# The image loop of an audio tower as a pipeline with a lag in images for every operation

## The chip, the cores and the metric

One core of a Trainium2 chip runs the whole program. The metric is device time in microseconds (us), the median of the runs. PE is the matrix engine (TensorE), DVE VectorE, ACT ScalarE, POOL GpSimd; SP issues the DMAs. Each engine works through its own list of instructions in order and waits at semaphores.

## The reference

For each of 64 images `x[b]` (256 x 64), three blocks run one after the other; the first two are the image loop.

```
x = relu(batchnorm(upsample2(enc)))                  # 64 channels x 512
for l in range(4):
    y1, y2 = split(conv1d(x, conv_ws[l], 5 taps))
    c = soft_sign(cond_ws[l] @ repeat(enc, 2) + cond_bs[l])
    x = sigmoid(y1) * (y2 + c) + x
h = out_w @ x + out_b                                # 80 tokens x 512
# attention over the 80 tokens, on layernorm(layernorm(h)) = xn
hid = xn @ W1.T                                      # 80 x 128
pair = relu(hid[i] - hid[j] + b1)                    # 80 x 80 x 128
sim = W3 @ relu(W2 @ pair + b2), diagonal 0
keys = the 8 largest sim of each row (a sparse mask)
h = h + layernorm(h) + softmax(q . k over keys) @ v @ Wout + bout
# then, over all 5120 tokens: 8 routed experts (2 of each token) and a shared one
```

The sigmoid is computed as (tanh(y/2) + 1) / 2, the soft sign as c / (1 + |c|).

## The kernel before

The function `tokens_and_attention` runs the image loop and `experts` the rest; both stand one after the other. Each engine has its own program in a block (`block.sync` for SP, `gpsimd`, `tensor`, `scalar`, `vector`), and each program is a `step` function that `schedule` calls per image `b`. In one step an engine does three things side by side: the convolution part of image `b` (`tok`), the pair part of image `b - 1` (`prs`) and the attention part of image `b - 2` (`att`). The order inside a step is written out by hand. `schedule` calls two steps alone, a loop of 31 turns with two steps each, and two steps at the end.

The state of the convolutions, `xs`, holds 64 channels twice, on partitions 0 to 63 and, shifted by one column, on 64 to 127, so that one matmul does two taps. `xc` holds the fifth tap's copy and the condition. A layer is: two matmuls from `xs` and one from `xc` into the PSUM bank Y (PE, lines 296 and 301), `gate`, a tanh, on ACT (442), two instructions of `conv_out` on DVE, the gated product (583) and the residual add (586), then on ACT `top_copy`, the copy of the new state to the upper half (448) and a shifted copy into `xc` (450). Y also takes the next image's upsampling (286), which ACT's two relus of line 430 write into `xs`.

The pair part has eight chunks of ten rows i (10 x 80 pairs): a difference on DVE (`diff`, 596), a relu with bias on ACT (`pair_relu`, 455), two matmuls into Z0 or Z1 (`chunk`, 325), a relu (462), and after every four chunks a product with W3 (`third`, 338). The chunks' differences and relus run as four single chunks and two doubles (4 and 5, 6 and 7). The similarities (`sim_rows`, line 520) go out to memory and come back transposed by DMA (lines 220 and 225), POOL clears the diagonal (261), DVE finds the eight largest (610, 613), the indices go out and come back to all partitions, and DVE makes a one-hot matrix `pick` with which PE gathers keys and values. DVE's last instruction of a step adds the output product to the residual (692, into `h1`).

```
                    pair_relu(4, 6)
                    gate(2)
                    top_copy(2)
                    relu(4)
                    pair_relu(6, 8)
```

are five lines of ACT's order.

Of the kernel before, what the change touches and what calls it, by code (L numbers as in the profile page):

```python
# [8 lines left out]
ALU = mybir.AluOpType  # L9
# [26 lines left out]
def tokens_and_attention(nc, t, later=()):  # L36
# [16 lines left out]
    with ExitStack() as ctx:  # L53
# [38 lines left out]
        xs = sb("xs", [128, PAD])  # L92
# [61 lines left out]
        up_done, cond_done, conv_done, tok_done = sem("up_done"), sem("cond_done"), sem("conv_done"), sem("tok_done")  # L154
        x_top, x_bot, xc_top, crep_done = sem("x_top"), sem("x_bot"), sem("xc_top"), sem("crep_done")
# [10 lines left out]
        at_chain, exp_in, exp_done, ao_done = sem("at_chain"), sem("exp_in"), sem("exp_done"), sem("ao_done")  # L166
# [6 lines left out]
        def schedule(eng, step, start):  # L173

            start(0, 0)
            step(0, 0, True, False, False)
            step(0, 1, True, True, False)
            with eng.Fori(1, B // 2) as n:  # L180
                step(n, 0, True, True, True)
                step(n, 1, True, True, True)
            step(B // 2, 0, False, True, True)
            step(B // 2, 1, False, False, True)
# [3 lines left out]
        def _(sp):  # L188
# [14 lines left out]
            def step(n, o, tok, prs, att):  # L203
                b = 2 * n + o
                if tok:

                    sp.wait_ge(up_done, b + 1)
                    sp.wait_ge(cond_done, b + 1)
                    src = t["xT"][b + 2] if isinstance(n, int) else t["xT"][bass.ds(b + 2, 1)].squeeze(0)
                    sp.dma_start(enc[0:CC, o % 2, :], src).then_inc(enc_in[o % 2], 16)  # L210
                if att:
                    a = b - 2
                    sp.wait_ge(idx_done, a + 1)
                    sp.dma_start(idx_d, idx[:, :]).then_inc(idx_out, 16)
                    sp.wait_ge(idx_out, 16 * a + 16)
                    sp.dma_start(idx_all[:, :, :], idx_d.partition_broadcast(S)).then_inc(idx_back, 16)
                if prs:
                    p = b - 1
                    sp.wait_ge(sim_rows_done, p + 1)
                    sp.dma_start(sim_d, sim_rows[:, :]).then_inc(sim_out, 16)  # L220
                    sp.wait_ge(sim_out, 16 * p + 16)
                    at_least(sp, sim_done, p)
                    for s in range(2):
                        for m in range(2):
                            sp.dma_start(sim_in[HALF * s:HALF * s + HALF, HALF * m:HALF * m + HALF],
                                         sim_d.rearrange("(g r) (i j) -> r g i j", g=4, i=CH)[2 * s + m]
                                         ).then_inc(sim_back, 16)
                if att:
                    sp.wait_ge(h1_done, a + 1)
                    dst = t["h1"][a] if isinstance(n, int) else t["h1"][bass.ds(a, 1)].squeeze(0)  # L230
                    sp.dma_start(dst, h1[:, :]).then_inc(h1_free, 16)
            schedule(sp, step, lambda n, o: None)
# [6 lines left out]
        def _(pool):  # L239
# [14 lines left out]
            def step(n, o, tok, prs, att):  # L254
                b, e = 2 * n + o, o % 2
                if att:
                    a = b - 2
                    pool.wait_ge(sim_back, 64 * a + 64)
                    if not tok:
                        pool.wait_ge(idx_done, a)  # L260
                    pool.tensor_tensor(sim[:, :], sim_in[:, :], off_diag[:, :], ALU.mult).then_inc(sim_done, 1)
                if tok:
                    pool.wait_ge(veps_done, 2 * b + 2)
                    pool.tensor_tensor(rstd[:, :], veps[:, :], minus_half[0:S, :].to_broadcast([S, 2]),  # L264
                                       ALU.pow).then_inc(rstd_done, 1)
            schedule(pool, step, lambda n, o: None)
# [3 lines left out]
        def _(pe):  # L270
# [3 lines left out]
            def start(n, o):  # L274

                b, e = 2 * n + o, o % 2
                pe.wait_ge(enc_in[e], 16 * (n + o // 2) + 16)
                for q in range(2):
                    mm = pe.matmul(C[:, q * T:q * T + T], cond_w[:, 128 * q:128 * q + 128], enc[:, e, :],
                                   start=True, stop=True)  # L280
                mm.then_inc(cond_done, 1)

            def upsample(n, o):
                e = o % 2
                for s in range(2):
                    mm = pe.matmul(Y[:, s * T:s * T + T], up_w[:, s, :], enc[0:CC, e, :], start=True, stop=True)
                mm.then_inc(up_done, 1)

            def layer(l, b, e, between=None):

                pe.wait_ge(x_top, 5 * b + l + 1)
                pe.wait_ge(x_bot, 5 * b + l + 1)
                if l == 0:
                    pe.wait_ge(xc_top, L * b + 1)
                for m in range(2):
                    pe.matmul(Y[:, 0:D], conv_w[:, l, m, :], xs[:, 2 * m:2 * m + D], start=(m == 0), stop=False)  # L296
                if between:
                    between()
                pe.wait_ge(xc_top, L * b + l + 1)
                pe.wait_ge(crep_done, L * b + l + 1)  # L300
                pe.matmul(Y[:, 0:D], conv_w[:, l, 2, :], xc[:, e, l, :], start=False,  # L301
                          stop=True).then_inc(conv_done, 1)

            def step(n, o, tok, prs, att):
                b, p, a = 2 * n + o, 2 * n + o - 1, 2 * n + o - 2
                e = o % 2

                def conv_layer(l):
                    if tok:
                        layer(l, b, e)  # L310

                def turn():

                    pe.wait_ge(xn_done, b + 1)
                    for k in range(KD):
                        mm = pe.transpose(X[:, S * k:S * k + S], xn[:, 128 * k:128 * k + 128], ident[0:S, 0:S])
                    mm.then_inc(xnT_psum, 1)

                def chunk(c):
                    if not prs:  # L320
                        return
                    pe.wait_ge(pair_done, NCH * p + c + 1)
                    at_least(pe, r2_done, NCH * p + c - 1)
                    for m in range(2):
                        mm = pe.matmul(Z[c % 2][PG * m:PG * m + PG, 0:CW], w2[:, :],  # L325
                                       pair[:, c, :, HALF * m:HALF * m + HALF],
                                       start=True, stop=True)
                    mm.then_inc(z_done, 1)

                def third(s):  # L330

                    if not prs:
                        return
# [1251 lines left out]
```

## Time and profile before

| | |
|---|---|
| runs, median of 3 | 3559.36 us (3549.56 to 3570.86) |
| profiled execution | 3542.47 us |
| its span, first to last instruction | 3539.5 us |
| mean granted clock of PE over the span | 0.945 |
| PE, DVE, ACT, POOL busy, share of the span | 89%, 63%, 56%, 10% |

The shares are averages over two stages with different limits; what the change can move lies in the image loop, the first 2198.4 us of the span. The granted clock is PE's clock as a share of its full speed: 1.00 is 2.4 GHz and 0.50 is 1.2 GHz.

### The profile page before, as it was taken

The page shows a single profiled execution, that of the slowest core. Times are in us where ns is not written, and L with a number is a line of the kernel's source. Part 1 is how long each engine was busy: PE and PEld are TensorE (multiplying, and loading weights), DVE is VectorE, ACT ScalarE, POOL GpSimd, SP SyncE. Part 2 cuts the span into 40 slices and gives each one's busy share as a digit, 9 for nine tenths or more (in the row PEclk, how much of TensorE's full clock was granted, in tenths as well). Part 3 has the DMA queues.
Part 4 walks back from the last instruction along what each step waited for, and adds up shares of the span by engine and source line. Part 5 has one row for each costly group of instructions (what it writes and reads, how often), then busy time and mean ns, then how long its engine had stood idle before and what let it go on. Part 6 is the DMA issues. An engine that isn't in the chain of part 4 may idle for free. (4 is left out here: it accounts for less than half of the span.)

```text
span 3539.5 us, 45425 instructions
## 1 busy us (share of the span) xinstructions
PE 3148.7 (89%) x13030; PEld 1764.5 (50%) x13031; DVE 2219.8 (63%) x3980; ACT 1985.3 (56%) x3227; POOL 341.9 (10%) x578
## 2 busy tenths in 40 slices
PE   5888888888888888888888886959999899999998
PEld 2333333333333333333333332955555578888886
DVE  4788777788788788888878875563332233344334
ACT  4888777788788888887888874203332211111111
POOL 0000000000000000000000000202222211112111
PEclk9999888999999999999999997559999999999999
DMA  4000000000000000000000001603433312113111
GB/s 131 21 20 17 23 15 23 17 20 23 20 18 23 20 20 20 23 20 17 23 20 17 23 20 45 210 10 127 133 128 107 111 65 104 60 60 109 68 60 48
DMA packets 105814, 180.55 MB, mean 51 GB/s; under 512 B 28954, under 2 KB 42603, under 8 KB 105260
## 3 DMA queue, kind: packets, MB, share of 16 engines
q1 hardware_dynamic: 92332, 135.96, 11.6%
q0 software_dynamic: 13440, 44.05, 3.8%
q8 instruction: 24, 0.39, 0.0%
q14 instruction: 18, 0.15, 0.0%
HBM read 112.17 MB, written 67.80 MB: 51 GB/s over the span
## 5 line engine op out<-in xcount | busy, mean ns | idle before, releaser
L296 PE MATMUL Y<-xs,conv_w 128*128 128x512 f32 x1028 | 537.8, 648 | 128.2 <-ACT xs L448 112.4
L325 PE MATMUL Z<-pair,w 128*64 128x400 f32 x2048 | 439.7, 529 | 91.3 <-ACT pair L455 91.3
L596 DVE TENSOR_TENSOR pair<-hT 128x800 f32<-128x800 f32 (+1 forms) x384 | 481.5, 1281 | 4.3 <-ACT hT L471 0.4
L455 ACT ACTIVATE pair<-pair,vectors 128x800 f32<-128x800 f32 (+1 forms) x384 | 445.9, 1177 | 1.9 <-DVE pair L596 0.4
L296 PEld LDWEIGHTS Y<-xs,conv_w 128*128 128x128 f32 x1028 | 183.8, 199 | 420.8 <-ACT xs L448 212.2
L1419 ACT ACTIVATE region<-ffn_GU 128x512 f32<-128x512 f32 x80 | 47.9, 599 | 534.9 <-PE ffn_GU L1367 485.6
L462 ACT ACTIVATE r<-Z,vectors 128x400 f32<-128x400 f32 x512 | 289.6, 590 | 43.1 <-PE Z L325 33.4
L325 PEld LDWEIGHTS Z<-pair,w 128*64 128x64 f32 x2048 | 113.9, 137 | 391.6 <-ACT pair L455 231.1
L1454 DVE TENSOR_TENSOR ffn_hid_lo<-region,ffn_hid_hi 128x512 fp32r<-128x512 f32 x80 | 55.4, 693 | 373.9 <-ACT ffn_hid_hi L1429 373.9
L301 PE MATMUL Y<-xc,conv_w 128*128 128x512 f32 x514 | 266.9, 601 | 0.0
L1188 PE MATMUL ffn_RGU<-region,ffn_x_T 128*128 x704 | 258.2, 489 | 1.5 <-ACT ffn_x_T L1212 1.5
L1365 PE MATMUL ffn_GU<-ffn_x_hi,ffn_w_hi 128*128 128x512 f32 x640 | 253.4, 396 | 1.4 <-DVE ffn_x_lo L1437 1.4
L1366 PE MATMUL ffn_GU<-ffn_x_lo,ffn_w_hi 128*128 128x512 f32 x640 | 253.7, 396 | 0.0
L1367 PE MATMUL ffn_GU<-ffn_x_hi,ffn_w_lo 128*128 128x512 f32 x640 | 253.4, 396 | 0.0
L583 DVE SCALAR_TENSOR_TENSOR gated<-th,Y 64x512 f32<-64x512 f32 x256 | 177.1, 692 | 105.8 <-ACT th L442 101.9
L448 ACT ACTIVATE xs<-xs 64x512 f32<-64x512 f32 x256 | 161.0, 629 | 141.9 <-DVE xs L586 138.8
L565 DVE RECIPROCAL cabs<-cabs 128x256 f32<-128x256 f32 x130 | 227.7, 1752 | 4.2
L692 DVE TENSOR_TENSOR h<-G,hx 80x512 f32<-80x512 f32 x64 | 44.0, 687 | 284.9 <-PE G L390 284.9
L442 ACT ACTIVATE th<-Y,gate_b 64x512 f32<-64x512 f32 x256 | 174.2, 680 | 59.1 <-PE Y L301 54.4
L264 POOL TENSOR_TENSOR rstd<-veps,minus_half 80x2 f32<-80x2 f32 x64 | 45.1, 704 | 1576.0 <-DVE veps L676 1576.0
L417 ACT ACTIVATE xc<-soft,vectors 64x512 f32<-64x512 f32 x259 | 186.1, 719 | 11.1 <-DVE soft L572 4.6
L1220 ACT ACTIVATE ffn_h_T<-ffn_RHP 96x256 f32<-96x256 f32 x88 | 33.4, 380 | 277.0 <-PE ffn_RHP L1177 277.0
(193 smaller groups left out, 5414.8 us busy)
## 6 DMA issues: line engine op xcount, KB each, us to landing
y_d<-ffn_y SPq DMA_DIRECT2D x88, 256.0 KB, 2.4
sim_d<-sim_rows SPq DMA_DIRECT2D x64, 200.0 KB, 1.9
idx_all<-idx_d SPq DMA_DIRECT2D x64, 200.0 KB, 2.5
h_d<-h SPq DMA_DIRECT2D x64, 160.0 KB, 2.0
ffn_h_in<-h_d SPq DMA_DIRECT2D x40, 256.0 KB, 2.8
xn_d<-ffn_xn SPq DMA_DIRECT2D x40, 256.0 KB, 2.1
region<-xn_d SPq DMA_DIRECT2D x10, 1024.0 KB, 9.4
region<-h_d SPq DMA_DIRECT2D x10, 1024.0 KB, 11.5
```

Of the source, the lines that this page charges most:

```text
L296: pe.matmul(Y[:, 0:D], conv_w[:, l, m, :], xs[:, 2 * m:2 * m + D], start=(m == 0), stop=False)
L301: pe.matmul(Y[:, 0:D], conv_w[:, l, 2, :], xc[:, e, l, :], start=False, stop=True).then_inc(conv_done, 1)
L325: mm = pe.matmul(Z[c % 2][PG * m:PG * m + PG, 0:CW], w2[:, :], pair[:, c, :, HALF * m:HALF * m + HALF], start=True, stop=True)
L417: act.activation(xc[CC:, e, l, :].rearrange("p (t s) -> p t s", s=2), soft[q, l // 2, :].unsqueeze(2).to_broadcast([CC, T, 2]), ACT.Identi ...
L455: act.activation(pair[:, lo:hi, :, :], pair[:, lo:hi, :, :], ACT.Relu, bias=b1).then_inc(pair_done, hi - lo)
L462: act.activation(r2[:, c, :], Z[c % 2][:, 0:CW], ACT.Relu, bias=b2).then_inc(r2_done, 1)
L565: dve.reciprocal(cabs[:, q], cabs[:, q]).then_inc(recip_done, 1)
L596: dve.tensor_tensor(pair[:, lo:hi, :, :].rearrange("p c i j -> p (c i) j"), hT[:, CH * lo:CH * hi].unsqueeze(2).to_broadcast(shape), hT[:, ...
L1188: mm = pe.matmul(GU[q][:, 0:2 * I], xT[:, q, k, :], eg_w[:, k, bass.ds(e, 1), :].squeeze(1), start=(k == 0), stop=(k == KD - 1))
L1365: pe.matmul(out, a_hi, b_hi, start=first, stop=False)
L1366: pe.matmul(out, a_hi, b_lo, start=False, stop=False)
L1367: return pe.matmul(out, a_lo, b_hi, start=False, stop=final)
```

## The change

Every operation becomes a function of its own with a lag in images: `image(n, o, lag)` gives the image `b = 2n + o - lag` that it works on in this step, the buffer, and whether there is such an image. A step on each engine is a list of such calls in a new order, and neighbours in it belong to images from `b + 3` to `b - 4`. `schedule` now has ten steps written out, a loop of 27 turns of two steps, and eight steps written out. `xs` gets two buffers, so an image's upsampled rows no longer overwrite the state of the image before. The differences and relus of chunks 4 to 7 are single, too. Several semaphores are split so that each operation waits for its own. The arithmetic is the same.

```diff
-        xs = sb("xs", [128, PAD])
+        xs = sb("xs", [128, 2, PAD])
...
+            for n in range(-2, 3):
+                for o in range(2):
+                    step(n, o)
+            with eng.Fori(3, B // 2 - 2) as n:
+                for o in range(2):
+                    step(n, o)
+            for n in range(B // 2 - 2, B // 2 + 2):
+                for o in range(2):
+                    step(n, o)
+
+        def image(n, o, lag):
...
+            b = 2 * n + o - lag
+            present = 0 <= b < B if isinstance(b, int) else True
+            return b, (o - lag) % 2, present
...
+                similarity_back(lag=2)
+                index_out(lag=2)
+                index_back(lag=2)
+                load_input(lag=-3)
+                similarity_out(lag=1)
+                store_h1(lag=3)
...
+                def conv(l, lag):
+                    b, e, present = image(n, o, lag)
+                    if present:
+                        if l == 0:
+                            pe.wait_ge(up_top_done, b + 1)
+                            pe.wait_ge(up_bot_done, b + 1)
+                        else:
+                            pe.wait_ge(x_top, L * b + l)
+                        for m in range(2):
+                            pe.matmul(Y[:, 0:D], conv_w[:, l, m, :], xs[:, e, 2 * m:2 * m + D], start=(m == 0), stop=False)
...
+                chunk(1, lag=1)
+                tokens(lag=0)
+                conv(0, lag=-1)
+                turn_ao(lag=3)
...
+                def up_top(lag):
+                    b, e, present = image(n, o, lag)
+                    if present:
+                        act.wait_ge(up_done, b + 1)
+                        at_least(act, tok_done, b - 1)
...
-                def pair_relu(lo, hi):
-                    if prs:
-                        act.wait_ge(diff_done, NCH * p + hi)
-                        act.activation(pair[:, lo:hi, :, :], pair[:, lo:hi, :, :], ACT.Relu,
-                                       bias=b1).then_inc(pair_done, hi - lo)
...
+                def pair_relu(c, lag):
+                    b, e, present = image(n, o, lag)
+                    if present:
+                        act.wait_ge(diff_done, NCH * b + c + 1)
+                        act.activation(pair[:, c, :, :], pair[:, c, :, :], ACT.Relu, bias=b1).then_inc(pair_done, 1)
...
+                top_copy(3, lag=-1)
+                similarity(lag=1)
+                up_top(lag=-2)
...
+                add_residual(lag=3)
+                top_eight(lag=2)
+                qkv_bias(lag=1)
```

**ACT, from the third layer's gate to its top copy.** Before, in the loop: `r<-Z` is a chunk's second relu, `pair<-pair` the pair relu of two chunks, `th` the gate, `xs<-xs` the top copy, `xc<-xs` the shifted copy. Rows of registers are the sequencer's.

```order
L462 ACTIVATE r<-Z,vectors 128x400 [waits w3_done,z_done] x2
L454 REGISTER_ALU
L455 ACTIVATE pair<-pair,vectors 128x1600 [waits diff_done]
L441 REGISTER_ALU
L442 ACTIVATE th<-Y,gate_b 64x512 [waits conv_done]
L447 REGISTER_ALU
L448 ACTIVATE xs<-xs 64x512 [waits x_bot]
L450 ACTIVATE xc<-xs 64x510
```

In the change `xnT<-X` is the affine part of the layernorm, `xc<-soft` the spread of a condition, and `hT<-X` the copy of the hidden rows.

```order
L519 ACTIVATE th<-Y,gate_b 64x512 [waits conv_done]
L547 ACTIVATE xnT<-X,vectors 128x80 [waits qkv_psum,xnT_psum]
L547 ACTIVATE xnT<-X,vectors 128x80 x3
L494 ACTIVATE xc<-soft,vectors 64x512
L526 ACTIVATE xs<-xs 64x512 [waits x_bot]
L33 REGISTER_ALU [waits hT_psum]
L556 ACTIVATE hT<-X 128x80 [waits diff_done]
L531 ACTIVATE xc<-xs 64x510
```

Between the gate and the top copy stood nothing; now four affine pieces of one image and a spread of another stand there, and the shifted copy no longer follows the top copy directly.

**DVE, around the last add, `h<-G,hx` (`h1`).** Before, it is the end of a step and the beginning of the next: the layernorm's result, two coefficients, the add, then the first layer's gated product.

```order
L682 TENSOR_SCALAR xn<-h,mv,rstd 80x512 [waits xnT_psum,rstd_done]
L685 TENSOR_SCALAR hx_scale<-rstd 80x1 [waits hx_done]
L686 TENSOR_SCALAR hx_shift<-rstd,mv 80x1
L692 TENSOR_TENSOR h<-G,hx 80x512 [waits h1_free,hx_done,wo_done]
L582 REGISTER_ALU
L583 SCALAR_TENSOR_TENSOR gated<-th,Y 64x512 [waits th_done]
```

In the change it stands behind a first layer's gated product and residual add, and the search for the eight largest (`top<-sim`) follows it.

```order
L694 SCALAR_TENSOR_TENSOR gated<-th,Y 64x512 [waits th_done]
L701 SCALAR_TENSOR_TENSOR xs<-gated,xs 64x512 [waits gated_done]
L848 TENSOR_TENSOR h<-G,hx 80x512 [waits h1_free,hx_done,wo_done]
L751 MEMSET turn 1x1 [waits sim_done]
L752 MAX top<-sim 80x8
L754 MEMSET turn 1x1 [waits top_done]
L755 MAX_INDEX idx<-top,sim 80x8
```

The add moved from behind its own step's layernorm to the middle of a step, and the search, which was between the third and fourth difference, now comes directly behind it.

**PE, from the last layer to the first of the next image.** Before: the last layer's third matmul (`Y<-xc`), two chunks (`Z<-pair`), the upsampling (`Y<-enc`), the tokens product (`C<-xs`).

```order
L301 MATMUL Y<-xc,conv_w 128x512
L322 REGISTER_ALU
L325 MATMUL Z<-pair,w 64x400 x2
L322 REGISTER_ALU
L325 MATMUL Z<-pair,w 64x400 x2
L286 MATMUL Y<-enc,up_w 128x256 x2
L375 REGISTER_ALU
L376 REGISTER_ALU
L377 MATMUL C<-xs,tok_w 80x512
L322 REGISTER_ALU
L325 MATMUL Z<-pair,w 64x400 x2
```

In the change the two products with W3 (`W<-r`) of an earlier image and a chunk stand between the last layer and the upsampling, and the first layer's matmuls of the next image (`Y<-xs`) follow the tokens product.

```order
L414 MATMUL W<-r,w 32x400 x4
L399 ISA
L33 REGISTER_ALU
L402 MATMUL Z<-pair,w 64x400 x2
L414 MATMUL W<-r,w 32x400 x4
L33 REGISTER_ALU
L332 MATMUL Y<-enc,up_w 128x256 x2
L399 REGISTER_ALU
L402 MATMUL Z<-pair,w 64x400 x2
L362 REGISTER_ALU
L363 MATMUL C<-xs,tok_w 80x512
L344 MATMUL Y<-xs,conv_w 128x512 x2
```

So more of other images' work lies between the last convolution and the upsampling, and one chunk and the tokens product between the upsampling and the next image's first convolution.

## Rows read from the trace of the kernel before

**Rows 1.** Windows, a steady period last: us; PE, PEld, DVE, ACT, POOL busy; clock

```profile
129.80:2198.40 2068.60, 1786.41 (x7476) 783.26 (x7475) 1632.02 (x2786) 1646.78 (x2582) 88.99 (x124) 0.96 0.06 20
2198.40:3539.50 1341.10, 1273.00 (x5268) 943.23 (x5268) 522.77 (x1084) 264.89 (x531) 248.64 (x441) 0.92 0.28 94
1198.95:1231.22 32.27, 27.91 (x124) 12.32 (x122) 26.45 (x46) 26.77 (x43) 1.52 (x2) 1.00 0.07 21
```

**Rows 2.** Line 442, the gates: duration ns, first and last start

```profile
L442 ACT ACTIVATE th<-Y,gate_b x256: 680/680/682, 29.5 to 2139.3; 64x512 f32<-64x512 f32 x128
```

**Rows 3.** Waits of ACT in two periods: us, times, longest

```profile
ACT xs L448 <- DVE xs L586: 4.3, 4, 1.8
ACT prob L498 <- DVE score L644: 1.5, 2, 0.8
ACT th L442 <- PE Y L301: 1.2, 2, 0.6
ACT hT L471 <- PE X L345: 1.1, 2, 0.6
ACT h L508 <- PE C L377: 1.0, 2, 0.5
```

**Rows 4.** Waits of DVE in the same two periods

```profile
DVE h L692 <- PE G L390: 7.5, 2, 3.7
DVE gated L583 <- ACT th L442: 2.1, 4, 0.6
```

**Rows 5.** Waits of PE in the same two periods

```profile
PE Y L296 <- ACT xs L448: 3.3, 2, 1.7
PE Z L325 <- ACT pair L455: 2.8, 4, 1.0
```

**Rows 6.** Windows before and at a fall of PE's clock

```profile
1153.00:1156.40 3.40, 2.39 (x10) 0.88 (x6) 2.87 (x6) 2.83 (x5) 0.00 (x0) 1.00 0.00 0
1156.40:1163.20 6.80, 6.80 (x20) 2.50 (x20) 3.31 (x12) 3.93 (x7) 0.69 (x1) 0.50 0.00 0
```

**Rows 7.** Timelines of PE, DVE and ACT through one layer: start us, us

```profile
1210.13 1.98 PE L296 MATMUL Y<-xs,conv_w 128*128 128x512 f32 x4
1211.95 1.02 PE L301 MATMUL Y<-xc,conv_w 128*128 128x512 f32 x2
...
1214.07 0.69 DVE L583 SCALAR_TENSOR_TENSOR gated<-th,Y 64x512 f32<-64x512 f32 x1
1214.79 0.69 DVE L586 SCALAR_TENSOR_TENSOR xs<-gated,xs 64x512 f32<-64x512 f32 x1
...
1213.07 0.68 ACT L442 ACTIVATE th<-Y,gate_b 64x512 f32<-64x512 f32 x1
1215.52 0.63 ACT L448 ACTIVATE xs<-xs 64x512 f32<-64x512 f32 x1 [1.76 <-DVE xs L586]
1216.05 0.61 ACT L450 ACTIVATE xc<-xs 64x510 f32<-64x510 f32 x1
```

**Rows 8.** Timelines of PE and ACT at the upsampling

```profile
1221.46 1.13 PE L286 MATMUL Y<-enc,up_w 64*128 64x256 f32 x4 [0.69 <-DVE gated L583]
...
1225.36 1.56 ACT L430 ACTIVATE xs<-Y,up_shift,up_scale 64x512 f32<-64x512 f32 x2
```

**Rows 9.** Lines by form in two periods, ACT and DVE: busy us, mean ns

```profile
L455 ACT ACTIVATE pair<-pair,vectors 128x800 f32<-128x800 f32 x8 | 7.4, 954 | 0.1
L455 ACT ACTIVATE pair<-pair,vectors 128x1600 f32<-128x1600 f32 x4 | 6.5, 1622 | 0.0
...
L596 DVE TENSOR_TENSOR pair<-hT 128x800 f32<-128x800 f32 x8 | 7.8, 1021 | 0.1
L596 DVE TENSOR_TENSOR pair<-hT 128x1600 f32<-128x1600 f32 x4 | 7.3, 1819 | 0.1
```

**Rows 10.** Timelines of ACT and POOL, similarities out and back

```profile
1227.20 0.59 ACT L520 ACTIVATE sim_rows<-W,vectors 128x400 f32<-128x400 f32 x1
...
1233.64 0.95 POOL L261 TENSOR_TENSOR sim<-sim_in,off_diag 80x80 f32<-80x80 f32 x1 [6.90 <-DMA sim_in<-sim_d]
```

More of the change, by code:

```diff
@@ L289, in layer @@
[L289 to L302, printed above, removed]
@@ L402, in _ @@
+            schedule(pe, step)
         @block.scalar
@@ L529, in first, with top_copy @@
-            def first(n, o):
-                absolute(n, o)
-                condition(n, o, range(L - 1))
-                for part in ("top", "bottom", "fifth"):
-                    upsampled(n, o, part)
-            schedule(act, step, first)
+                def top_copy(l, lag):
+                    b, e, present = image(n, o, lag)
+                    if present:
+                        act.wait_ge(x_bot, L * b + l + 1)
+                        act.activation(xs[0:CC, e, 2:2 + D], xs[CC:, e, 1:1 + D], ACT.Copy).then_inc(x_top, 1)
@@ new lines, in affine @@
+                def affine(lag):
+                    b, e, present = image(n, o, lag)
+                    if present:
+                        act.wait_ge(xnT_psum, b + 1)
+                        at_least(act, qkv_psum, b)
+                        for k in range(KD):
+                            ins = act.activation(xnT[:, k, :], X[:, S * k:S * k + S], ACT.Identity,
+                                                 bias=beta[:, k:k + 1], scale=gamma[:, k:k + 1])
+                        ins.then_inc(xnT_done, 1)
@@ new lines, in ao_copy @@
+                def ao_copy(lag):
+                    b, e, present = image(n, o, lag)
+                    if present:
+                        act.wait_ge(aoT_psum, b + 1)
+                        at_least(act, wo_done, b)
+                        act.activation(aoT[0:KQ, :], G[0:KQ, 1, 0:S], ACT.Copy).then_inc(aoT_done, 1)
+                gate(0, lag=-1)
+                relu(1, lag=1)
+                pair_relu(4, lag=1)
+                top_copy(0, lag=-1)
+                relu(2, lag=1)
@@ new lines, in step @@
+                residual(lag=1)
+                shifted_copy(1, lag=-1)
+                token_bias(lag=0)
+                spread(2, lag=-1)
+                gate(1, lag=-1)
+                pair_relu(5, lag=1)
+                relu(3, lag=1)
+                top_copy(1, lag=-1)
+                absolute(lag=-2)
+                shifted_copy(2, lag=-1)
+                relu(4, lag=1)
+                pair_relu(6, lag=1)
+                pair_relu(7, lag=1)
+                gate(2, lag=-1)
+                affine(lag=0)
```

864 lines of the change are left out of this document (476 added, 388 removed).

## The prediction

> **What bounds the kernel now.** I read the windows by stage first. The image loop takes about 2200 of 3539.5 us, the expert part after it 1341.1 [rows 1], and the diff touches only the loop. The tanh gates of the convolution layers, four to an image, run from 29.5 to 2139.3 us [rows 2]; from one image's first gate to its last is some 21 us (an estimate, two thirds of a period), so 63 periods share 2089 us: 33.15 us each on average. The steady period in the third row of [rows 1] is 32.27 us. In it ACT is busy 26.77 us, DVE 26.45, PE 27.91 (its records are pipelined, so the true need is less). No engine is full: each is idle some 4 to 6 us per image.
>
> The waits over two periods say why. DVE waits 7.5 us in two pieces for the output product before its last instruction, `h1`, and 2.1 for gates [rows 4]; ACT waits 4.3 for the residual add before its top copy, 1.5 for the scores, 1.2 for the convolution, 1.1 and 1.0 more [rows 3]; PE waits 3.3 for the top copy and 2.8 for the pair relus [rows 5]. These are waits of in-order queues on each other at different moments of one image: while ACT stands at `top_copy`, relus of ready pairs are queued behind it. So the order bounds the loop, not one engine.
>
> The gap between 33.15 and 32.27 is TensorE's clock. It fell to 0.50 (1.2 GHz) for 6.80 us after a stretch in which PE was busy 2.39 of 3.40 us [rows 6], where it waits 0.69 us for the last gated product before `upsample` [rows 8] and again behind it. Over 63 periods this is 63 x 0.88 = 55 us.
>
> **The change, part by part.**
>
> *Order.* The first order fence shows ACT: between `gate` and `top_copy` of one layer there was nothing, so ACT waited 1.76 us for two DVE instructions [rows 7]; now four `affine` pieces and a `spread` stand there. The second shows DVE: `add_residual` (line 692 before) was the step's last, right behind the layernorm it follows; its product is now issued in the next step and the add stands between two other things. The third shows PE: `upsample` used to stand after two chunks and now has third(0), chunk, third(1) between it and the last convolution. With waits gone, an image takes as long as the fullest queue. I add the three up.
>
> ACT: 32.27 less its waits. The five rows of [rows 3] come to 9.1 us in two periods, 4.55 each, which leaves 27.72; busy time alone is 26.77. The gaps of a full queue remain and small waits are not in the five rows: I take 27.35. To this the change adds two instructions: the relus of chunks 4 to 7 are four of 800 in place of two of 1600. Alone that is 2 x (2 x 954 - 1622) = 572 ns, in a chain that overlaps less; I take 0.5 (bounds 0.35 and 0.57) [rows 9]. The shifted copy used to follow the top copy directly and started 0.53 us behind it, though the copy takes 0.63 [rows 7]; three such neighbours an image are parted: 0.3. Sum 28.15 us, bounds 27.5 and 29.0.
>
> DVE: 32.27 less 4.8 is 27.47, busy 26.45; I take 27.0. The differences of chunks 4 to 7 as four singles cost 2 x (2 x 1021 - 1819) = 446 ns at the mean of the singles [rows 9]: 27.45.
>
> PE: 32.27 less 3.05 (the two rows of [rows 5]) is at most 29.2 and its busy 27.91 counts tails of matmuls that others hide; each group of [rows 7] ends 0.1 to 0.2 us after the next could begin, so its need is nearer 26. Its work does not change.
>
> So ACT becomes the bound, with 28.15 us, and DVE stands 0.7 below it.
>
> The Trainium skill, page Perfetto Trace Analysis, section Optimizing Scalar/DVE Operations, speaks against the split: an operation pays a fixed cost, about 93 ns on ScalarE and 60 on VectorE from SBUF, so that larger operations help where the engine is saturated, which is what ACT becomes. By its figures two more instructions cost 0.19 us of ACT an image in place of the 0.5 taken above, and the time would be some 20 us lower (an estimate from that page). No run of this case yet shows which holds in a full queue.
>
> *The loop through Y.* One PSUM bank, Y, carries all four layers, and the change leaves this chain as it is. From [rows 7], one layer: matmuls 1210.13 to the end at 1212.97, 2.84; gate 0.68, gated product 0.69, residual add 0.69, top copy 0.63; five hand-overs of 0.03 to 0.05: 5.7 us. Three of these, then the last layer up to its gated product (4.4), then upsampling 1.13 and its two relus 1.56 with hand-overs [rows 8]: 17.1 + 4.4 + 2.8 = 24.3 us. The two `xs` buffers take the tokens product out of this loop (upsampled rows no longer overwrite the state it reads); before, the relus had to wait for it. 24.3 is below 28.15: the loop has 3.85 us to lose per image.
>
> *The round trip of the similarities.* `similarity` ends on ACT at 1227.79, and POOL ends `off_diagonal` at 1234.59: 6.8 us through SP and four DMAs [rows 10]. In the new DVE order `top_eight` waits for it. The shortest way from the same `similarity` to `top_eight` is: two upsample relus 1.56, convolution 2.84, gate 0.68, gated 0.69, residual 0.69, `add_residual` 0.69, hand-overs 0.25: 7.4 us. It fits, with 0.6 to spare; DVE's instructions behind it (`qkv_bias`, two differences, the moments) are what a late DMA would hold. SP's own order moves `similarity_back` ahead of the index DMAs and `similarity_out` behind the input load; both waits in front (`up_done`, `idx_done`) are for earlier images, so I cost this at nothing, under the 0.6. Two waits are new on ACT. `up_top` waits for the tokens product of two images earlier, long done. `hidden_copy` waits for the last of the image before's eight differences, as there is one `hT`; queued behind it is the shifted copy of the third layer, for which PE's last convolution waits. DVE makes that difference before its `moments`, some ten ACT instructions earlier, so I cost it at nothing; late by x, it adds x to the loop through Y, which has 3.85 us to lose.
>
> *Small waits left.* With 28.15 on ACT and instructions of 0.6 to 0.95 us that meet across queues, not all will meet exactly. Bounds are 0 and the 1.05 us by which one late instruction of each layer would add (4 x about a quarter of a microsecond; the nearest row is the 0.69 us before `upsample` in [rows 8], once an image); I take 0.45. **Period 28.6 us.**
>
> *The clock.* PE does the same work in 28.6 in place of 32.27 us, and its wait before `upsample` is covered by other matmuls, so I take no drops. If they stay, 55 us.
>
> *Ends.* The prologue of five double steps holds only what is present, so the first image's chain is as long as before. At the end, what follows the last gate was 59.1 us (2139.3 to 2198.4) for two steps; now it is spread over three, whose orders hold each other up: +15 us (bounds 0 and half of 59, 30).
>
> **Sum.** 63 x (33.15 - 28.6) = 287 us gained, of which 55 from the clock, 15 lost at the end: 3539.5 - 272 = 3267.5 us of span; with the 3.0 us that lay around the span, 3270. The profiled execution (3542.47) is 0.5% below the median of the runs (3559.36); as the drops that make runs differ should go, I leave 3270 as the median.
>
> **The rivals.**
>
> A. *The loop through Y stays the bound.* Of its 24.3 us, 14 hand-overs go to ACT or DVE queues that are full. An arriving instruction finds another in progress; half of a mean 0.8 us is 0.4, and 14 x 0.4 = 5.6: period 29.9, 3270 + 63 x 1.3 = 3352 us. For it: every order on ACT has a chunk's relu (0.95) close to a gate. Against it: queues that repeat each period settle on an order in which most arrivals are early.
>
> B. *The clock still drops* as often as before: 3270 + 55 = 3325 us. For it: `upsample` and `tokens` remain side by side, and the first convolution behind them waits for the upsample relus (1.56 us, in which PE has only one chunk and `tokens` to do). Against: the longest idle stretch gets shorter.
>
> C. *The other side: the round trip decides.* DVE is held at `top_eight` for all that it exceeds 7.4 us, and ACT, which needs DVE's differences, with it. To be slower than 33.15 it must last 7.4 + 4.55 = 11.95 us, 5.2 more than [rows 10] show; at 13 us the period is 34.2 and the time 3270 + 63 x 5.6 = 3623. For it: SP issues four pieces one after the other behind other waits. Against: the same DMAs took 6.8 us.
>
> D. *The orders do not mesh*, and ACT keeps about half of its waits: 28.15 + 2.3 = 30.45 and more, near 31: 3270 + 63 x 2.4 = 3421 us.
>
> **How the numbers follow.** Forecast 0.59, A 0.20, B 0.12, D 0.04, C 0.03, no measurable change 0.02. What a measurement of this kernel can tell from no change is about 0.5%, 18 us; all cases but C lie far below 3541, so faster 0.95, same 0.02, slower 0.03. The range: its low end is ACT at 27.8 with no small waits and nothing lost at the end, 3539.5 - 63 x 5.35 + 3 = 3205, of which I take 3215; its upper end takes in B and most of A: 3370.
>
> **What would show it.** Right: one period near 28.6 in the windows, ACT busy over 95% of it with no wait over 0.5 us, `add_residual` and `top_copy` without their 3.7 and 1.8 us; pair relus at 0.95 each; granted clock 1.00 through the loop; the expert part unchanged near 1341. Wrong: PE waiting over 0.7 us for top copies in each layer while ACT is busy (A); stretches at 0.50 (B); DVE idle before `top_eight` for the DMA (C); ACT idle more than 2 us an image (D).

## The result, and the profile after

The changed kernel took 3265.31 us (median of 4 runs, 3264.23 to 3271.96), the kernel before, run beside it, 3554.46: a ratio of 0.919, 95% interval 0.917 to 0.922. That is 289 us less; 3270 was forecast, 3215 to 3370 as its range. The profiled execution's span is 3263.7 us, 275.8 below that of before.

Two groups of lines say where the time went: the gates and the last adds (line, engine, operation, count, duration min/median/max in ns, first and last start).

```profile
L519 ACT ACTIVATE th<-Y,gate_b x256: 663/681/683, 27.7 to 1848.5; 64x512 f32<-64x512 f32 x128
L848 DVE TENSOR_TENSOR h<-G,hx x64: 685/687/690, 145.6 to 1921.9; 80x512 f32<-80x512 f32 x64
```

From first gate to last are 1820.8 us; [rows 2] have 2109.8. That is 289.0 us gained. From the last gate to the end of the loop (1922.6) are 74.1 us; before, 59.1: 15.0 lost. The first gate is 1.8 us earlier. 289.0 - 15.0 + 1.8 = 275.8.

The windows (us; PE, PEld, DVE, ACT, POOL busy; clock; DMA share; GB/s) of the loop, of one period and of the expert part answer to [rows 1]:

```profile
78.40:1863.60 1785.20, 1763.88 (x7516) 754.95 (x7516) 1616.84 (x2916) 1698.80 (x2741) 65.52 (x125) 1.00 0.08 23
1002.60:1031.17 28.57, 28.38 (x123) 12.18 (x122) 26.08 (x48) 27.23 (x45) 1.04 (x2) 1.00 0.08 23
1922.60:3263.70 1341.10, 1272.27 (x5268) 942.86 (x5268) 522.94 (x1084) 265.41 (x531) 248.72 (x441) 0.92 0.28 94
```

The reader is to see three things: the period is 28.57 us with ACT busy for 27.23 of it (95%), the clock stays at 1.00 through the whole loop, and the expert part is unchanged.

The waits in two periods (us, times, longest), which answer to [rows 3 to 5]; PE has no row here any more:

```profile
DVE gated L694 <- ACT th L519: 3.6, 6, 1.0
ACT th L519 <- PE Y L354: 1.0, 4, 0.3
ACT hT L556 <- PE X L382: 0.5, 2, 0.3
```

The waits for `top_copy` (4.3 us), `h1` (7.5) and the pair relus are gone, as the forecast had them. One layer on ACT shows how: between its gate and the top copy, where ACT once stood idle for 1.76 us [rows 7], stand the affine pieces and a spread.

```profile
1012.91 0.68 ACT L519 ACTIVATE th<-Y,gate_b 64x512 f32<-64x512 f32 x1 [0.29 <-PE Y L354]
1013.62 1.35 ACT L547 ACTIVATE xnT<-X,vectors 128x80 f32<-128x80 f32 x4
1014.99 0.72 ACT L494 ACTIVATE xc<-soft,vectors 64x512 f32<-64x512 f32 x1
1015.73 0.63 ACT L526 ACTIVATE xs<-xs 64x512 f32<-64x512 f32 x1
```

The differences and pair relus by form in two periods (busy us, mean ns), to be held against [rows 9]:

```profile
L744 DVE TENSOR_TENSOR pair<-hT 128x800 f32<-128x800 f32 x16 | 15.1, 981 | 0.1
L570 ACT ACTIVATE pair<-pair,vectors 128x800 f32<-128x800 f32 x16 | 14.9, 955 | 0.2
```

DVE spends 15.1 us on them as before (7.8 + 7.3): its split costs no busy time. ACT spends 14.9 in place of 13.9: 0.5 us an image, as priced.

### The profile page after: what moved, and what is told of

It is laid out like the page before. It is cut to its first block and busy times, and to the rows that moved or that the text cites. A ratio compares the mean times of both kernels' runs of the same rounds, so it can differ in the third digit from the quotient of the medians.

```text
span 3263.7 us, 44866 instructions
## 1 busy us (share of the span) xinstructions
PE 3114.8 (95%) x13012; PEld 1733.9 (53%) x13013; DVE 2197.0 (67%) x4104; ACT 2008.9 (62%) x3348; POOL 317.3 (10%) x578
## 5 line engine op out<-in xcount | busy, mean ns | idle before, releaser
L344 PE MATMUL Y<-xs,conv_w 128*128 128x512 f32 x1024 | 514.5, 625 | 31.1 <-ACT xs L526 15.5
L744 DVE TENSOR_TENSOR pair<-hT 128x800 f32<-128x800 f32 x512 | 482.0, 981 | 7.1 <-ACT hT L556 5.2
L570 ACT ACTIVATE pair<-pair,vectors 128x800 f32<-128x800 f32 x512 | 476.6, 955 | 5.3 <-DVE pair L744 0.5
L344 PEld LDWEIGHTS Y<-xs,conv_w 128*128 128x128 f32 x1024 | 175.9, 191 | 277.4 <-issue 176.3
L577 ACT ACTIVATE r<-Z,vectors 128x400 f32<-128x400 f32 x512 | 300.9, 588 | 9.9 <-PE Z L402 2.0
L354 PE MATMUL Y<-xc,conv_w 128*128 128x512 f32 x512 | 280.4, 629 | 3.4
L674 DVE RECIPROCAL cabs<-cabs 128x256 f32<-128x256 f32 x128 | 215.3, 1724 | 2.2
L701 DVE SCALAR_TENSOR_TENSOR xs<-gated,xs 64x512 f32<-64x512 f32 x256 | 177.0, 691 | 8.7
L1376 PEld LDWEIGHTS ffn_RGU<-region,ffn_x_T 128*128 128x128 f32 x704 | 127.5, 191 | 91.2 <-issue 44.6
L1428 DVE SCALAR_TENSOR_TENSOR ffn_hidden<-ffn_th,ffn_RGU 128x192 f32<-128x192 f32 x88 | 31.1, 354 | 210.7 <-ACT ffn_th L1412 210.7
```

The source lines that it names most:

```text
L344: pe.matmul(Y[:, 0:D], conv_w[:, l, m, :], xs[:, e, 2 * m:2 * m + D], start=(m == 0), stop=False)
L570: act.activation(pair[:, c, :, :], pair[:, c, :, :], ACT.Relu, bias=b1).then_inc(pair_done, 1)
L577: act.activation(r2[:, c, :], Z[c % 2][:, 0:CW], ACT.Relu, bias=b2).then_inc(r2_done, 1)
L674: dve.reciprocal(cabs[:, q], cabs[:, q]).then_inc(recip_done, 1)
L744: dve.tensor_tensor(pair[:, c, :, :], hT[:, CH * c:CH * c + CH].unsqueeze(2).to_broadcast(shape), hT[:, :].unsqueeze(1).to_broadcast(shape ...
L1376: mm = pe.matmul(GU[q][:, 0:2 * I], xT[:, q, k, :], eg_w[:, k, bass.ds(e, 1), :].squeeze(1), start=(k == 0), stop=(k == KD - 1))
```

## The experiments

The theory: ACT's queue, nearly full, sets the 28.57 us; the rivals: PE's queue, which the profile calls busy for 28.38, DVE's, or a chain that changes engines. Periods below are from the adds of `h1` between 400 and 1700 us, last start less first over their count less one: (1688.2 - 402.5) / 45 = 28.57 for the change. The kernels e5 to e12 ran on other chips than e1 to e4, and the change was not run beside them; so a difference of some 10 us from its 3265 counts only where the period shows it too.

**Which engine sets the period.** Three kernels each give one engine one more instruction per image, whose result nobody reads or which is written twice (the lines are shortened).

```diff
+    act.activation(spare[CC:, :] ..., soft[q, l // 2, :] ...)             # e1, ahead of spread(1)
+    dve.tensor_scalar(spare[:, :, :], idx_all ..., key_no ...)            # e2, ahead of pick_rows
+    pe.matmul(G[0:S, 0, 0:D], aoT[:, :], wout[:, :], start=True, stop=True)   # e3, ahead of out_product
```

> The changed kernel with one more ACT instruction per image: the spread of the second layer's condition is written once more, into a buffer that nobody reads (0.72 us in the profile of the changed kernel). If ACT's queue sets the period, every image pays all of it: 28.57 + 0.74 = 29.3 us, 64 x 0.74 = 47 us, about 3312 us in all. If PE or DVE sets it, ACT's 1.3 us per image that is not busy takes it in and the time stays within 10 us of 3265. If a chain that changes engines (the loop through Y) sets it, part of the 47 us shows.

> The changed kernel with one more DVE instruction per image: the one-hot matrix is made once more, into a buffer that nobody reads (0.80 us). DVE waits 1.8 us per image for the gates in the changed kernel. If ACT's queue sets the period, the 0.80 us comes out of these waits: within 10 us of 3265. If DVE's queue or a chain through it sets the period, 64 x 0.8 = 51 us more, about 3316.

> The changed kernel with one more matmul per image on PE: the output product is issued twice into the same bank (80 x 512, 0.9 to 1.0 us of PE). The profile calls PE busy for 28.38 of 28.57 us, but its records count the tails of matmuls. If that busy time is the need, PE sets the period and the time rises by 64 x 0.9 = 58 us to about 3323. If ACT's queue sets it, the need of PE is 1 to 2.5 us lower than its busy time and the time stays within 10 us of 3265.

Measured: 3302.38, 3279.57 and 3280.16 us: +37, +14 and +15. The adds of the three (45 and twice 46 in the window) give the periods 29.17, 28.72 and 28.71:

```profile
L851 DVE TENSOR_TENSOR h<-G,hx x45: 685/687/690, 409.5 to 1693.0; 80x512 f32<-80x512 f32 x45
```
```profile
L851 DVE TENSOR_TENSOR h<-G,hx x46: 685/687/690, 406.6 to 1699.2; 80x512 f32<-80x512 f32 x46
```
```profile
L850 DVE TENSOR_TENSOR h<-G,hx x46: 685/689/690, 406.5 to 1698.4; 80x512 f32<-80x512 f32 x46
```

Of DVE's 0.80 us the period takes 0.15 and of PE's 0.9 to 1.1 some 0.14. Of ACT's 0.72 it takes 0.60, and that is nearly all that the instruction takes up in the queue, since the next one begins 0.62 us after it:

```profile
1018.35 0.72 ACT L496 ACTIVATE spare<-soft,vectors 64x512 f32<-64x512 f32 x1
1018.97 0.70 ACT L496 ACTIVATE xc<-soft,vectors 64x512 f32<-64x512 f32 x1
```

ACT's idle time takes in none of it. By the windows of 45 periods of the change and 44 of e1 (the fourth of the busy times is ACT's) ACT is idle for 1.34 and 1.35 us per period:

```profile
402.50:1688.20 1285.70, 1277.06 (x5447) 548.32 (x5446) 1173.88 (x2117) 1225.42 (x1982) 46.73 (x90) 1.00 0.08 23
409.50:1693.00 1283.50, 1251.59 (x5326) 536.62 (x5324) 1147.59 (x2069) 1224.05 (x1981) 45.57 (x88) 1.00 0.07 23
```

So the chain that sets the pace runs through ACT, and PE's 28.38 busy is not need. But e1 can't tell ACT's queue from a chain of several engines that passes through it: the added instruction stands just ahead of the first layer's gate, for which DVE waits 1.03 us in the change and 1.63 in e1, so it makes the loop through Y longer too. The kernels below that take work off ACT tell more.

**Joined relus.**

```diff
-                pair_relu(6, lag=1)
-                pair_relu(7, lag=1)
+                two_relus(6, lag=1)
...
-                pair_relu(2, lag=0)
-                pair_relu(3, lag=0)
+                two_relus(2, lag=0)
```

> The changed kernel with two pairs of relus on ACT that stand side by side (chunks 2 and 3, chunks 6 and 7) joined into instructions of 1600 elements. Two singles in a row take 1.80 us in the changed kernel's profile, one double took 1.62 in the kernel before. If ACT's queue sets the period, 2 x 0.18 = 0.36 us per image and 23 us in all are gained: about 3242. By a fixed cost per instruction of 93 ns (Trainium skill, Perfetto Trace Analysis) it would be 12 us: about 3253. Rival: the first chunk of each pair now comes out 0.7 us later, PE's chunk waits for it and the relus and the loop through Y behind it come late: no gain, or up to 20 us slower.

Measured: 3257.39 us, 8 us faster; the period 28.41, 0.16 less. By the rows of the relus it should have been 0.36. ACT's busy time did fall by 0.37 us per period, from 27.23 to 26.86, but its idle time rose from 1.34 to 1.55:

```profile
401.80:1680.30 1278.50, 1275.13 (x5447) 548.22 (x5446) 1175.12 (x2115) 1208.59 (x1891) 46.70 (x90) 1.00 0.08 23
```

That the rest was lost to later first chunks was not tried apart. The Trainium skill (Perfetto Trace Analysis, Optimizing Scalar/DVE Operations) with its fixed cost of 93 ns per ScalarE instruction gives 0.19 us for two, an estimate: it is nearer to what the period shows, but half of the 0.37 by which ACT's busy time fell.

**The split undone in either order.** The singles alone in the order of before (e5), and the doubles in the new order (e10):

```diff
-                    pair_relu(4, 6)          # e5, in the kernel before; (6, 8) and the two diffs alike
+                    pair_relu(4, 5)
+                    pair_relu(5, 6)
...
-                pair_relu(4, lag=1)          # e10, in the changed kernel; 6 and 7 and the diffs alike
+                two_relus(4, lag=1)
...
-                pair_relu(5, lag=1)
```

> The kernel before with the differences and relus of chunks 4 to 7 single, as in the change, and everything else, the order too, as it was. ACT gets two and DVE two more instructions per image. If the order's waits take up the small costs, the time stays within 15 us of the kernel before. If each pays as the prediction priced it (0.5 us on ACT, 0.45 on DVE) and both lie on the chain, 64 x 0.5 to 0.95 = 32 to 60 us slower. Rival: the finer grain alone brings the chunks earlier and part of the gain: 20 us or more faster.

> The changed kernel with the differences and relus of chunks 4 to 7 as doubles again, in the new order (the double relu of 4 and 5 where that of 4 stood). By ACT's queue alone two relus less per image gain 0.18 + 0.28 = 0.46 us, 29 us in all: about 3236. Rival: the double relu of 4 and 5 stands ahead of the first layer's top copy and lasts 0.67 us longer than the single; the top copy, the first layer's next convolution and its gate come late by as much, and ACT has nothing to put there: 64 x 0.2 to 0.67 = 13 to 43 us slower than 3265.

Measured: e5 3526.03 us against 3564.1 of before, 38 faster (ratio 0.988, 0.986 to 0.990). e10 3310.28 us, 45 slower than the change; its period is (1698.3 - 411.9) / 44 = 29.24, 0.67 more. In e10 these waits are new, in two periods:

```profile
ACT xs L526 <- DVE xs L706: 1.6, 2, 0.8
PE Y L344 <- ACT xs L526: 1.6, 2, 0.8
```

ACT's first top copy is queued behind the longer relu, PE's next convolution waits 0.8 us for it, and ACT, from whose second layer a relu went away, waits 0.8 for the residual add. That is the rival of the expectation. ACT's busy time is 26.86 us per period, 0.37 less than in the change, and its idle time 2.37 in place of 1.34. That the double relu of 4 and 5 does it is borne out by e4 above and e11 below: they join the relus of 2 and 3 and of 6 and 7, e11 the differences of 4 to 7 besides, and both are faster than the change. In e5, at the full clock the period is (1568.3 - 1016.8) / 17 = 32.44, no shorter than the 32.27 of [rows 1]; its gain goes with a clock of 0.99 in place of 0.97 over 400 to 1700 us:

```profile
400.00:1700.00 1300.00, 1124.57 (x4826) 495.89 (x4822) 1055.80 (x1868) 1080.10 (x1752) 58.10 (x79) 0.99 0.07 20
```
```profile
400.00:1700.00 1300.00, 1133.25 (x4739) 495.81 (x4738) 1035.23 (x1763) 1049.60 (x1646) 56.28 (x78) 0.97 0.06 20
```

The second is the kernel before. Why the finer grain keeps the clock up was not tried apart.

**One state buffer.**

```diff
-   xs[0:CC, e, ...], xs[CC:, e, ...], xs[:, e, ...]
+   xs[0:CC, 0, ...], xs[CC:, 0, ...], xs[:, 0, ...]
...
-                        at_least(act, tok_done, b - 1)
+                        at_least(act, tok_done, b)
```

> The changed kernel with one state buffer in place of two: the upsampled rows of the next image overwrite the state, so that up_top waits for the tokens product of the same image. In the changed kernel's profile the tokens product starts at 1024.53 and ends at 1025.61, and up_top starts at 1023.90 on ACT: it would have to wait about 1.7 us, and the first convolution of the next image starts as much later. If ACT's queue has little room, most of it is lost: 28.57 + 0.9 to 1.7, 58 to 109 us slower, 3323 to 3374. Rival: the loop through Y has 3.85 us to lose, other instructions of ACT move ahead in phase, and the buffer is worth nothing: within 10 us of 3265.

Measured: 3404.87 us, 140 slower, more than expected; period (1693.1 - 402.8) / 42 = 30.72. In two periods:

```profile
PE Y L344 <- ACT xs L511: 3.6, 2, 1.8
ACT xs L503 <- PE C L363: 3.4, 2, 1.7
```

ACT waits 1.7 us for the tokens product, as computed, and PE 1.8 us for the upsampled rows behind it; the granted clock is 0.98 over 400 to 1700 us. So the second buffer is a part the new order can't do without.

**The clock by itself.** PE's wait ahead of the upsampling, in the kernel before, filled with matmuls that nobody reads.

```diff
+                    for k in range(4):
+                        pe.matmul(X[:, 5 * S:512], conv_w[:, 0, 0, :], conv_w[:, 1, 0, 0:512 - 5 * S], start=True, stop=True)
                     pe.wait_ge(gated_done, L * b + L)
```

> The kernel before with four matmuls of 128 x 112 into an unused part of bank X in front of the wait for the last gated product (about 0.75 us of PE into a wait of 0.69). If PE's clock falls because of the waits around the upsampling, and this is what separates the mean period of 33.15 us from the steady one of 32.27, the granted clock stays at 1.00 through the image loop and 40 to 55 us are gained: about 3505. If the clock falls all the same, or if a lower clock costs the kernel before nothing because its order waits elsewhere, the time stays within 10 us, or is up to 10 slower for what the filler holds up.

Measured: 3480.94 us against 3564.1, 83 faster (ratio 0.976, 0.974 to 0.978) with the same order and 1.15 us more of work for PE per image. The spans of the profiled executions, 3482.8 and 3539.5, are only 56.7 us apart, since the profiled one of before is among its faster ones. The clock is 1.00 over 400 to 1700 us:

```profile
400.00:1700.00 1300.00, 1167.34 (x5207) 537.31 (x5203) 1065.21 (x1811) 1077.79 (x1689) 58.45 (x80) 1.00 0.07 21
```

The period is (1580.2 - 1031.3) / 17 = 32.29, the steady 32.27 of [rows 1]. So of the 289 us between the gates some 57 are the clock's, and some 232 the order's, the buffer's and the split's.

**One place of the order undone.**

```diff
                 gate(2, lag=-1)
+                top_copy(2, lag=-1)
                 affine(lag=0)
                 spread(3, lag=-1)
-                top_copy(2, lag=-1)
```

> The changed kernel with one place of ACT's order undone: the third layer's top copy stands directly behind its gate again, ahead of the four affine pieces and the spread that the change put between. In the changed kernel's profile the gate ends at 1013.59 and the residual add at 1015.10: ACT would wait 1.5 us there. If ACT's queue sets the period and the order's worth is that such waits are covered, nearly all is paid: 64 x 1.4 = 90 us, about 3355. If ACT has room elsewhere (its 0.75 us of waits per image), half of it: about 3310. If a single place of the order does not matter: within 10 us of 3265.

Measured: 3471.32 us, 206 slower: one line gives back over two thirds of the gain. Its period is (1687.4 - 413.0) / 40 = 31.86. The largest of its new waits in two periods, and a window behind that layer's gate with the next convolution in it:

```profile
PE X L382 <- ACT xnT L547: 3.5, 2, 1.7
DVE pair L744 <- ACT hT L556: 3.3, 2, 1.9
ACT xs L526 <- DVE xs L701: 3.1, 2, 1.5
ACT hT L556 <- PE X L382: 1.5, 2, 1.0
```
```profile
1002.42 3.23 PE L344 MATMUL Y<-xs,conv_w 128*128 128x512 f32 x4
...
1000.00:1004.00 4.00, 2.91 (x10) 2.09 (x11) 2.08 (x4) 2.98 (x8) 0.00 (x0) 0.70 0.00 0
```

ACT waits the 1.5 us of the expectation. Behind it the affine pieces come late, PE waits 1.7 us for them, the hidden rows 1.0, DVE's first difference 1.9; and the granted clock is 0.70 in that window, a mean of its two levels (1.2 and 2.4 GHz), and 0.95 over 400 to 1700 us; the convolution takes 3.23 us in place of 1.98. How much of the 206 us is the clock's was not tried apart. The expectation had the first wait and none of those behind it.

**Copies on POOL.** The waits that go with the move are left out of the lines.

```diff
-   act.activation(xc[0:CC, e, l, 0:D - 2], xs[CC:, e, 3:1 + D], ACT.Copy).then_inc(xc_top, 1)
+   pool.wait_ge(x_bot, L * b + l)
+   pool.tensor_tensor(xc[0:CC, e, l, 0:D - 2], xs[CC:, e, 3:1 + D],
+                      nought[CC:, :].to_broadcast([CC, D - 2]), ALU.add).then_inc(xc_top, 1)
```

> The changed kernel with its three shifted copies of an image on POOL in place of ACT (as an add of zero, 64 x 510). ACT loses 3 x 0.62 = 1.85 us of work per image. POOL's price for such a tile is in no row so far; it has 27 us of idle time per image, and PE needs a copy only 1.98 us after it begins a layer. If ACT's queue sets the period and DVE stands 0.7 us below, the period falls to DVE's 27.2 to 27.9: 64 x 0.7 to 1.3 = 45 to 83 us faster, 3182 to 3220. Rival: POOL's copies are so slow (over 2.5 us) that the third matmul of each layer waits for them, or they slow DVE down: no gain or slower than 3265.

Measured: 3275.14 us, 10 slower, and the period (1672.4 - 407.7) / 44 = 28.74, 0.17 more, though ACT's busy time fell by 1.32 us to 25.91. PE waits for no POOL copy. The timeline of POOL and DVE shows what became slower (start us, us):

```profile
1017.18 1.36 DVE L746 TENSOR_SCALAR xn<-h,mv,rstd 80x512 f32<-80x512 f32 x1
1017.23 1.03 POOL L321 TENSOR_TENSOR xc<-xs,nought 64x510 f32<-64x510 f32 x1 [0.67 <-DVE xs L721]
...
1024.47 0.69 DVE L796 TENSOR_TENSOR prod<-G,qkv 80x512 f32<-80x512 f32 x1
...
1024.52 1.03 POOL L321 TENSOR_TENSOR xc<-xs,nought 64x510 f32<-64x510 f32 x1 [6.25 <-DVE xs L721]
1025.19 0.64 DVE L805 TENSOR_TENSOR score<-prod 80x256 f32<-80x256 f32 x1
```

A copy takes 1.03 us. DVE's `xn` beside it takes 1.36 us (0.54 in the change), the `score` 0.64 (0.42), the product that reads the PSUM bank G is as before. DVE, on which the prediction had 0.7 us to spare, gets 1.04 more. It is then busy for 94% and still waits 1.0 us per image for a gate, so it isn't full either; that the two held instructions cost the gain is tried in e11. Both end 0.28 us after the copy beside them (1018.54 after 1018.26, 1025.83 after 1025.55). The Trainium skill (SBUF — State Buffer, SBUF: two separate sides) has it that VectorE and GpSimd share a pair of ports under an exclusive lock, held for a whole instruction, which VectorE takes in a two-port mode or, against a GpSimd instruction that reads SBUF, with two SBUF inputs. The two common ends agree with a lock. By the same section of the Trainium skill whichever starts first gets the pair; here the record of `xn` begins 0.05 us before the copy's, and `xn` is held all the same.

Kernel e11 leaves the copy beside `xn` on ACT, moves the other two, and joins two relus and three pairs of differences:

```diff
-                shifted_copy(1, lag=-1)      # ACT; to POOL, and 3 alike
-                diff(2, lag=1)               # 4 and 5, 6 and 7 alike
-                diff(3, lag=1)
+                two_diffs(2, lag=1)
-                pair_relu(6, lag=1)          # 2 and 3 alike
-                pair_relu(7, lag=1)
+                two_relus(6, lag=1)
```

> The changed kernel with two of the three shifted copies on POOL (the one that ran beside DVE's xn stays on ACT), the relus of chunks 2 and 3 and of 6 and 7 joined, and the differences of 2 and 3, 4 and 5, 6 and 7 joined. ACT loses 2 x 0.62 + 0.36 = 1.6 us per image, DVE 3 x 0.07 = 0.2 and pays 0.2 for the score that still runs beside a POOL copy. When all three copies were on POOL, DVE's xn took 1.36 us in place of 0.54 and the score 0.64 in place of 0.42; that ate the gain. If that was the cause, the period falls by 0.4 to 0.8 us to 27.8 to 28.2: 3214 to 3240. If the three copies failed for another reason (the waits of POOL, PE's third matmul), no more than the 8 us of the joined relus is gained: about 3257.

Measured: 3240.23 us (3236.3 to 3242.41), ratio 0.914, 0.911 to 0.917: 25 us under the change, the fastest of all, at the upper end of what was expected. The period is (1692.2 - 426.2) / 45 = 28.13, 0.44 less, and `xn` is back at 542 ns:

```profile
L746 DVE TENSOR_SCALAR xn<-h,mv,rstd 80x512 f32<-80x512 f32 x35 | 19.0, 542 | 1.1
```

So holding up `xn` was a cause of e8's loss. What each part gives is open: by e4 the relus are worth 8 of the 25 us, the joined differences were not run without the copies. Neither ACT nor DVE is full now: ACT is busy for 26.04 us of the period, 1.19 less than in the change, and DVE for 26.11. Whether PE's queue or a chain holds this kernel was not tried.

Kernel e12 is e11 with single operations moved in the orders of PE, ACT and DVE, among them (PE):

```diff
                 third(0, lag=2)
-                chunk(0, lag=1)
                 third(1, lag=2)
-                upsample(lag=-1)
+                chunk(0, lag=1)
                 chunk(1, lag=1)
+                upsample(lag=-1)
                 tokens(lag=0)
                 conv(0, lag=-1)
```

> The kernel with two copies on POOL and joined relus and differences, with single operations moved by one to three places in the orders of PE, ACT and DVE, so that what the last profile showed waiting is fed earlier: on ACT the absolute (DVE's reciprocals wait for it) two places up, relu 5 and relu 7 up, the exponent down one; on PE the transposes one chunk up; on DVE qkv_bias behind the moments. In that profile DVE is busy for 26.1 of 28.13 us and waits 1.4 for gates, ACT is busy for 26.0 and waits 1.4. If the order still holds the engines up, 0.3 to 0.7 us per image go: 3195 to 3221. Rival: PE's queue, busy for 28.1 of 28.13 by its records, is what is left, or each wait moves elsewhere: within 10 us of 3240.

Measured: 3267.45 us, 27 slower than e11; the expectation missed. The period is (1698.0 - 408.0) / 45 = 28.67. With one chunk less between the upsampling and the next convolution, PE waits there, its weight loads (PEld) 1.69 us and its matmuls 0.85, and the granted clock is 0.79 in the window:

```profile
1002.68 0.30 PEld L360 LDWEIGHTS Y<-xs,conv_w 128*128 128x128 f32 x2 [1.69 <-ACT xs L519]
1002.71 3.26 PE L360 MATMUL Y<-xs,conv_w 128*128 128x512 f32 x4 [0.85 <-ACT xs L527]
...
1002.00:1010.00 8.00, 7.29 (x20) 3.20 (x21) 4.98 (x7) 6.32 (x9) 0.78 (x2) 0.79 0.02 4
```

Other operations moved with it, so that this move is the cause is argued from the rows and not shown.

## Why the prediction came out as it did

- **The order's waits go, and the fullest queue remains.** The waits went: 28.57 us against 28.6, ACT busy for 95%, no wait of ACT over 0.3 us. e9 shows that the order does it: 206 us, with the clock, hang on one place.
- **ACT is that queue.** Held for work that is added: e1's instruction shows nearly in full. It did not hold for work that is taken off. ACT's busy time fell by 0.37 us per image in e4, 1.32 in e8, 0.37 in e10 and 1.19 in e11; the period fell by 0.16 in e4 and 0.44 in e11 and rose by 0.17 in e8 and 0.67 in e10. So ACT's queue is not the only bound. By the waits of e10 a chain through several engines stands close below it, and the sum, which takes the fullest queue alone, has no term for that.
- **Terms that cancelled.** That 28.57 met 28.6 so closely is partly luck. ACT's busy time rose by 0.46 us, from 26.77 to 27.23, where 0.5 + 0.3 was added; so the full queue is 28.57 - 0.75 of waits = 27.82 and not 28.15, and the small waits are 0.75 and not 0.45.
- **The split costs 0.5 us on ACT and 0.446 on DVE.** This is the step that failed, in what it was worth. ACT's busy price held against before, and DVE's is nothing; but in the new order the doubles cost 0.67 us per image (e10), so the split is worth 43 us where the sum charged ACT 0.5 us for it. E4 and e11 point to the split of 4 and 5, with a top copy queued behind; joining 6 and 7, together with 2 and 3, is a small gain. The Trainium skill has, in the section cited beforehand (Perfetto Trace Analysis, Optimizing Scalar/DVE Operations), that breaking up instructions may let work be completed sooner where ScalarE or VectorE isn't saturated but causes bubbles on other engines. e10 agrees as to the bubbles, PE's 0.8 us, with ACT busy for 92% of the period.
- **The loop through Y has 3.85 us to lose.** Not as room for any wait: behind a relu that lasts 0.67 us longer the top copy comes late, and the period of e10 grows by 0.67. Lateness in the loop also leaves ACT without work behind it (0.8 us of wait), which the sum over the loop can't show.
- **Two state buffers take the tokens product out of the loop.** Held, and worth more than its 1.7 us an image (109 us): 140 us with the clock (e6).
- **The round trip of the similarities fits.** Held: `similarity` ends at 1023.99 and POOL at 1030.47, 6.5 us (6.8 forecast), and `top_eight` starts 1.2 us later, twice the room expected (0.6).

```profile
1023.40 0.59 ACT L584 ACTIVATE sim_rows<-W,vectors 128x400 f32<-128x400 f32 x1
...
1030.12 0.35 POOL L296 TENSOR_TENSOR sim<-sim_in,off_diag 80x80 f32<-80x80 f32 x1 [22.31 <-DMA sim_in<-sim_d]
...
1031.72 0.23 DVE L752 MAX8 top<-sim 80x8 f32<-80x80 f32 x1
```

- **The clock's drops go, 55 us.** Held; filled alone (e7) they were 56.7 us between the profiled executions and 83 between the medians. The runs of before differ with their granted clock (0.948 at 3531.5 us, 0.935 at 3572.2), so its median holds more drops than its profiled execution. That is also why the medians are 289 us apart and the profiled spans 276.
- **Ends.** +15.0 at the end, as forecast. "The first image's chain is as long as before" missed: its last add comes at 145.6 in place of 129.1 us, since its work is spread over more steps. The sum goes by gates, so it did not show.
- **Rivals.** A left a trace: DVE waits 1.8 us an image for gates, most of it for the first layer's (1.03). PE's matmuls wait for no top copy, only its weight loads do, 1.1 us an image. B, C and D did not come about in the change; the clock fell in e6, e9 and e12.

## What to carry to other kernels

When in-order queues bound a loop, add up each queue without its waits; the fullest gives a floor for the period, and a chain through several engines can stand close by. Test it by giving each engine one more instruction, since busy shares (PE's 99% here) don't tell, and by taking one away, since only that shows what else is near. Price a split or a join by what stands queued behind the instruction, not by its busy time alone. A short wait of PE can cost twice, once as a wait and once as a slower clock for the matmuls behind it, so look at the granted clock of every stretch behind a new wait.

## What the runs showed of the hardware

- Beside a POOL copy within SBUF, DVE's `xn` took 1.36 us in place of 0.54 and its `score` 0.64 in place of 0.42; a DVE product with a PSUM operand took 0.69 as before (e8).
- One more ACT instruction of 0.72 us took up 0.62 us of the queue, and the period grew by 0.60 (e1).
- After a stretch in which PE's matmuls waited 1.7 us (e9), or its weight loads 1.7 and its matmuls 0.85 (e12), the same four matmul passes took 3.23 and 3.26 us in place of 1.98. A wait of this length alone does not always do it: in e7 PE waits 1.62 and 1.65 us for a top copy in two neighbouring periods, and the granted clock is 1.00 over 400 to 1700 us.
- Matmuls that nobody reads, 1.15 us of PE per image, made the kernel before 83 us faster (e7).
